# Key sums taken with the key eviction, the value bias folded into the output bias, and a new order of the work

### Which function is being tuned?

```python
# x: (16, 256, 256), ctx: (16, 77, 256); 16 heads of 16
def cross_attention(q, k, v):
    qh = split_heads(q @ Wq + bq)
    kh = split_heads(k @ Wk + bk)
    vh = split_heads(v @ Wv + bv)
    attn = sparsemax(einsum('bhqd,bhkd->bhqk', qh, kh) * 16 ** -0.5)   # each row sums to 1
    out = einsum('bhqk,bhkd->bhqd', attn, vh)
    return merge_heads(out) @ Wo + bo

x = x + cross_attention(layernorm(x), ctx, ctx)
# FFN: one shared expert and 8 experts, all computed, the top 2 weighted by a sigmoid
x = x + moe(layernorm(x))       # each expert: square(relu(x @ w1.T)) @ w2.T
```

### What was edited?

The key eviction is split into one ACT instruction for each batch and half, and each also accumulates the sum of what it writes into the 78th column; the DVE reduction that did this is gone. The values leave PSUM by a plain ACT copy and no longer by a DVE addition of the value bias. Instead TensorE multiplies the value bias, spread to 128 columns, with Wo once, and DVE adds the product to the output bias once. In `fill()` this product stands behind the first values. The load of x of batch 0 moves from first on its queue to fourth, behind Wq, Wk and the transposed x of batch 0. The order of `fill()` and of `turn()` is written anew on four engines (ACT, PE, DVE and POOL); the `turn()` of all of them begins at another point of the cycle. One excerpt, of PE's `fill()`, stands for these.

```diff
-        bv_sb = sb("bv_sb", [NK, D])
+        bv_sb = sb("bv_sb", [P, KC])
...
-            sp.dma_start(x_sb[:, 0], x[0].rearrange("(t p) d -> p t d", p=P)).then_inc(x_loaded[0], 16)
             sp.dma_start(wq_sb[:], chunked(wq)).then_inc(q_loaded, 16)
             sp.dma_start(wk_sb[:], chunked(wk)).then_inc(k_loaded, 16)
             load_direct(0)
+            sp.dma_start(x_sb[:, 0], x[0].rearrange("(t p) d -> p t d", p=P)).then_inc(x_loaded[0], 16)
...
             def new_keys(b):
-                pool.wait_ge(keys_summed.sem, keys_summed.at(b // 2))
+                pool.wait_ge(k_taken.sem, k_taken.at(b // 2))
...
             def new_residual(b, p):
                 if b == 0:
-                    pool.wait_ge(o_loaded, 16 * 2)
+                    pool.wait_ge(bias_whole, 1)
...
             def pair_keys(i):
                 act.wait_ge(k_done.sem, k_done.at(i))
                 for c in range(KC):
-                    last = act.activation(kT[:, c, 2 * i:2 * i + 2, 0:NK],
-                                          h_ps[:, 1, c, 0:2 * NK].rearrange("p (b n) -> p b n", b=2),
-                                          ACT.Identity, bias=bk_sb[:, c:c + 1])
+                    for j in range(2):
+                        last = act.activation(kT[:, c, 2 * i + j, 0:NK], h_ps[:, 1, c, j * NK:(j + 1) * NK],
+                                              ACT.Identity, bias=bk_sb[:, c:c + 1],
+                                              accum_out=kT[:, c, 2 * i + j, NK:NK + 1])
                 last.then_inc(k_taken.sem, 1)
+
+            def take_values(i):
+                act.wait_ge(v_done.sem, v_done.at(i))
+                act.activation(v_all[:, 2 * i:2 * i + 2, :], y_ps[0:NK], ACT.Copy).then_inc(v_taken.sem, 1)
...
+            def turned_bias():
+                pe.wait_ge(o_loaded, 16 * 2)
+                pe.wait_ge(bv_loaded, 16)
+                pe.wait_ge(v_taken.sem, v_taken.at(0))
+                for k in range(KC):
+                    last = pe.matmul(y_ps[:, 0, :], bv_sb[:, k:k + 1].broadcast_to([P, P]), wo_sb[:, k, :],
+                                     start=(k == 0), stop=(k == KC - 1))
+                last.then_inc(bias_turned, 1)
...
-            def pair_values(i):
-                dve.wait_ge(v_done.sem, v_done.at(i))
-                dve.tensor_tensor(v_all[:, 2 * i:2 * i + 2, :], y_ps[0:NK],
-                                  bv_sb[:].rearrange("p (o d) -> p o d", o=1).broadcast_to([NK, 2, D]),
-                                  ALU.add).then_inc(v_taken.sem, 1)
-
-            def key_sums(i):
-                dve.wait_ge(k_taken.sem, k_taken.at(i))
-                dve.tensor_reduce(kT[:, :, 2 * i:2 * i + 2, NK], kT[:, :, 2 * i:2 * i + 2, 0:NK], AX.X, ALU.add
-                                  ).then_inc(keys_summed.sem, 1)
+            def whole_bias():
+                dve.wait_ge(bias_turned, 1)
+                dve.tensor_tensor(bo_sb[:], bo_sb[:], y_ps[:, 0, :], ALU.add).then_inc(bias_whole, 1)
...
                 direct_product(0, 0)
                 pair_keys(0)
                 direct_product(0, 1)
-                pair_context(1)
                 direct_bias(0, 0)
                 direct_bias(0, 1)
                 new_scores(0, 0)
+                pair_values(0)
+                new_scores(0, 1)
                 raw_queries(0, 0)
-                new_scores(0, 1)
+                pair_context(1)
                 raw_queries(0, 1)
                 raw_queries(1, 0)
+                turned_bias()
                 raw_queries(1, 1)
-                pair_values(0)
+                pair_values(1)
```

More of the change, by code:

```diff
@@ L585, in fill @@
                 subtract(3, 1, 1, 1)
+                new_keys(4)
                 late_rstd(2)
@@ L598, in fill @@
                 subtract(4, 0, 0, 1)
+                new_residual(4, 0)
                 new_rstd(5)
+                new_keys(5)
                 subtract(4, 0, 1, 0)
                 subtract(4, 0, 1, 1)
+                late_rstd(3)
+                subtract(4, 0, 2, 0)
+                subtract(4, 0, 2, 1)
+                late_pick(3)
+                late_weight_roots(3)
+                subtract(4, 0, 3, 0)
             def turn(b, p, q, ahead, new, mid, late, old, aged):
-                if late:
-                    new_keys(b - 2)
                 if old:
[L607 to L617, removed]
                     subtract(b - 3, q, 3, 1)
@@ L632, in turn @@
                     subtract(b - 2, p, 1, 1)
+                if mid:
+                    new_rstd(b - 1)
+                if old:
+                    late_rstd(b - 3)
+                if late:
+                    subtract(b - 2, p, 2, 0)
+                    subtract(b - 2, p, 2, 1)
+                if old:
+                    late_pick(b - 3)
+                    late_weight_roots(b - 3)
+                if late:
+                    subtract(b - 2, p, 3, 0)
             fill()
@@ L860, in fill @@
                 direct_queries(1, 1)
-                pair_context(4)
+                pair_keys(3)
+                take_values(3)
                 new_scores(1, 1, 0)
                 take_raw(9)
-                pair_keys(3)
+                pair_context(4)
                 sign_or_relu(0, 0, 3, 0)
+                new_scores(1, 1, 1)
                 sign_or_relu(0, 0, 3, 1)
+                pair_context(5)
                 pair_keys(4)
-                pair_context(5)
-                new_scores(1, 1, 1)
+                take_values(4)
+                take_raw(10)
+                new_sums(2, 0)
                 sign_or_relu(1, 1, 0, 0)
+                take_values(5)
+                pair_context(6)
+                new_squares(2, 0)
                 mid_attention(0, 0)
-                take_raw(10)
-                pair_context(6)
                 pair_keys(5)
-                new_sums(2, 0)
                 sign_or_relu(1, 1, 0, 1)
@@ L901, in fill @@
                 late_turned(0, 0, 1)
+                sign_or_relu(1, 1, 2, 0)
                 sign_or_relu(1, 1, 2, 1)
+                late_sigmoids(0)
+                take_values(7)
                 pair_keys(7)
-                late_sigmoids(0)
+                new_scores(2, 0, 0)
                 old_shared(0)
-                new_scores(2, 0, 0)
                 late_roots(0)
+                new_sums(3, 1)
                 sign_or_relu(1, 1, 3, 0)
+                new_squares(3, 1)
+                sign_or_relu(1, 1, 3, 1)
+                new_scores(2, 0, 1)
+                store_root(3, 1)
                 old_square(0, 0)
-                sign_or_relu(1, 1, 3, 1)
+                mid_attention(1, 0)
                 old_square(0, 1)
-                new_scores(2, 0, 1)
-                mid_attention(1, 0)
+                mid_attention(1, 1)
+                sign_or_relu(2, 0, 0, 0)
+                late_pieces(1, 0, 0)
                 old_square(0, 2)
[L915 to L920, removed]
                 late_pieces(1, 0, 1)
@@ new lines, in fill @@
+                late_turned(5, 1, 1)
+                late_sigmoids(5)
+                sign_or_relu(6, 0, 2, 0)
+                sign_or_relu(6, 0, 2, 1)
+                old_square(4, 4)
+                old_square(4, 5)
+                spread_root(7)
+                scaled_bias(7)
+                old_square(4, 6)
+                sign_or_relu(6, 0, 3, 0)
+                late_roots(5)
+                sign_or_relu(6, 0, 3, 1)
+                old_square(4, 7)
+                new_scores(7, 1, 0)
@@ L1136, in turn @@
+                new_scores(7, 1, 1)
+                old_square(4, 8)
+                mid_attention(6, 0)
+                old_shared(5)
+                mid_attention(6, 1)
+                old_square(5, 0)
+            def turn(b, p, q, ahead, new, mid, late, old, aged):
+                if new:
+                    sign_or_relu(b, p, 0, 0)
                 if ahead:
                     new_sums(b + 1, q)
-                    new_squares(b + 1, q)
-                if late:
-                    old_square(b - 2, 0)
@@ L1141, in turn @@
-                if new:
-                    sign_or_relu(b, p, 0, 0)
                 if mid:
                     late_pieces(b - 1, 0, 0)
-                    late_pieces(b - 1, 0, 1)
-                if late:
-                    old_square(b - 2, 1)
                 if new:
@@ L1150, in turn @@
                 if mid:
+                    late_pieces(b - 1, 0, 1)
                     late_pieces(b - 1, 0, 2)
                     late_pieces(b - 1, 1, 0)
+                if late:
+                    old_square(b - 2, 1)
+                if mid:
                     late_pieces(b - 1, 1, 1)
                     late_pieces(b - 1, 1, 2)
+                if ahead:
+                    new_squares(b + 1, q)
+                if mid:
                     late_heads(b - 1)
@@ L1157, in turn @@
                     sign_or_relu(b, p, 1, 0)
-                if ahead:
-                    store_root(b + 1, q)
```

(185 more changed lines are left out.)

686 lines of the change are left out of this document (282 added, 404 removed).

### What does the profiler show before the change?

One profiled execution on the slowest core, in us unless ns is written; L12 is line 12 of the kernel. 1 busy time (PEld: TensorE's weight loads), 2 busy tenths in 40 slices (PEclk: granted clock), 3 DMA queues, 4 the chain that ended last, 5 costly groups with the idle time before them and its releaser, 6 DMA issues. The chain is left out here.

```text
span 821.0 us, 14162 instructions
## 1 busy us (share of the span) xinstructions
PE 749.7 (91%) x4468; PEld 607.1 (74%) x4468; DVE 600.9 (73%) x1577; ACT 513.2 (63%) x1016; POOL 546.9 (67%) x632
## 2 busy tenths in 40 slices
PE   5998787899799999999899999899898999999998
PEld 4776576678587877777787777777787777778887
DVE  1788568778777878887888788887888787883211
ACT  2566658566657676867666666767666666665311
POOL 1657585768778877868686778778686878583200
PEclk9999898999999999999999999999999999999999
DMA  9670021100311111211120201211120101101010
GB/s 243 220 249 8 20 58 22 65 17 11 72 46 48 38 48 27 79 33 66 22 84 15 83 7 23 79 33 66 24 70 27 59 15 15 53 14 65 2 64 14
DMA packets 51916, 45.20 MB, mean 55 GB/s; under 512 B 26209, under 2 KB 47742, under 8 KB 49790
## 3 DMA queue, kind: packets, MB, share of 16 engines
q1 hardware_dynamic: 46401, 41.84, 16.6%
q10 hardware_dynamic: 5437, 2.43, 1.8%
HBM read 36.55 MB, written 6.44 MB: 52 GB/s over the span
## 5 line engine op out<-in xcount | busy, mean ns | idle before, releaser
L441 POOL TENSOR_TENSOR over<-S,tau 128x1232 f32<-128x1232 f32 x128 | 287.5, 2261 | 93.6 <-DVE tau L1894 89.3
L1372 PE MATMUL h_ps<-x1nT,w_sb 128*128 128x256 f32 x1152 | 291.7, 389 | 13.4 <-DVE g L2019 13.3
L1385 PE MATMUL y_ps<-w_sb,hid 128*128 128x256 f32 x1152 | 281.7, 382 | 4.1 <-ACT hid L826 4.1
L1372 PEld LDWEIGHTS h_ps<-x1nT,w_sb 128*128 128x128 f32 x1152 | 213.0, 192 | 51.5 <-DVE g L2019 19.5
L1385 PEld LDWEIGHTS y_ps<-w_sb,hid 128*128 128x128 f32 x1152 | 214.4, 190 | 39.7 <-ACT hid L826 8.4
L1858 DVE TENSOR_REDUCE fsum<-over 128x16 f32<-128x1232 f32 x96 | 137.1, 1429 | 29.3 <-POOL over L441 28.3
L764 ACT ACTIVATE signs<-over 128x1232 bf16<-128x1232 f32 x96 | 117.9, 1228 | 43.8 <-POOL over L441 42.9
L826 ACT ACTIVATE hid<-g 128x512 f32<-128x512 f32 x144 | 89.6, 624 | 81.8 <-PE y_ps L1385 62.3
L2019 DVE SCALAR_TENSOR_TENSOR g<-h_ps,sw_all 128x512 f32<-128x512 f32 x128 | 86.7, 685 | 71.8 <-PE h_ps L1372 43.4
L441 POOL TENSOR_TENSOR attn<-S,tau 128x1232 f32<-128x1232 f32 x32 | 71.6, 2253 | 28.7 <-DVE tau L1905 28.7
L1851 DVE MAX8 top<-S 128x8 f32<-128x77 f32 x512 | 74.8, 224 | 10.1 <-ACT S L754 10.1
(11 more groups left out here) (136 smaller groups left out, 939.7 us busy)
## 6 DMA issues: line engine op xcount, KB each, us to landing
sw_all<-sw_scratch SPq DMA_DIRECT2D x16, 1024.0 KB, 4.7
x_sb<-in_x SPq DMA_DIRECT2D x16, 256.0 KB, 2.8
w_sb<-in_w SPq DMA_DIRECT2D x4, 1024.0 KB, 6.5
out_y<-wk_sb SPq DMA_DIRECT2D x16, 256.0 KB, 2.2
g<-in_x_turned SPq DMA_DIRECT2D x8, 256.0 KB, 3.3
q_raw<-q_scratch SPq DMA_DIRECT2D x8, 256.0 KB, 4.9
root_all<-root_scratch ACTq DMA_DIRECT2D x14, 128.0 KB, 3.1
x1nT<-in_x_turned SPq DMA_DIRECT2D x5, 256.0 KB, 5.8
```

Source lines behind the costliest of these rows:

```text
L441: return pool.tensor_tensor(dst, S[:, p, t, :, 0:NK], tau[:, p, t].rearrange("p (h o) -> p h o", o=1).broadcast_to([P, NH, NK]), ALU.subtract)
L1372: last = pe.matmul(h_ps[:, i % 2, c, :], w1_sb[:, e, k, c * P:(c + 1) * P], x1nT[:, p, k, :], start=(k == 0), stop=(k == KC - 1))
L1385: last = pe.matmul(y_ps[:, t, :], hid[:, i % 2, c, t * P:(t + 1) * P], w2_sb[:, e, c, :], start=(i == 0 and t == 0 and c == 0), stop=(i == ...
```

### How fast was the old version?

| | before |
|---|---|
| median of 3 runs | 822.46 us (820.42 to 822.84) |
| the profiled execution's own time | 822.8 us |
| its span | 821.0 us |
| PE busy | 749.7 us, 91% |
| DVE busy | 600.9 us, 73% |
| POOL busy | 546.9 us, 67% |
| ACT busy | 513.2 us, 63% |
| DMA, mean | 55 GB/s |

### Faster or slower?

The edit saved 2.3% of the run time.

The changed kernel takes 802.97 us (median of 3; 801.7 to 803.79), before 822.46 us: a ratio of 0.977 with a 95% interval of 0.974 to 0.980. The profiled execution has a span of 802.0 us, 19.0 us less. The forecast of a faster kernel holds; its size does not, and its range (806 to 826 us) misses the time.

A forecast was written before the change was run, and what follows sets the result against it. The prediction took TensorE to bound the kernel. It summed 3 to 5 us less idle time, 1 to 2 us of clock and 1 us from the turns to about 6 us less: 816 us, 8 times in 10 between 806 and 826 us.

The forecast's parts named there:

- TensorE bounds the kernel: Whole kernel: TensorE is busy 749.7 of 821.0 us, nearly all of it stays; only idle stretches and clock can give time.
- Idle time lies mostly in the filling stage: Three windows between 60 and 160 us: 17.3 us of TensorE idle time, with the clock at 0.93, 0.84 and 0.91.
- 9 us freed on VectorE bring batches 0 to 2 forward by 3 to 5 us: Filling stage: removing value evictions (5.4 us) and key sums (3.7 us) brings attention forward; TensorE's idle time falls as much.
- A denser TensorE wins back 1 to 2 us of clock: Filling stage: with less idle time, TensorE regains 1 to 2 us through a higher granted clock.
- The later load moves the start by less than 1 us: Kernel start: loading x of batch 0 later shifts the start by less than 1 us either way.
- The new turn is nearly the old one rotated: 1 us won: Repeating turns: waits are spread over ten or more places; between 3 us won and 2 us lost, 1 us won likeliest.
- ScalarE's 12 us more will mostly fit: Filling stage: copies and key evictions add up to 5.4 + 7 us; ScalarE has 5 to 7 us idle per 20.
- The rival of 828 us: ScalarE's extra work delays normalisation in three or four batches; the new turn loses 0.3 us each time; slower: 0.17.

### Why was the prediction right in its direction and wrong in its size?

The main cause of the measured 19.5 us is the new order of the repeating turns. In each turn one loop closes: GpSimd subtracts tau from the scores, ScalarE works on the difference, VectorE steps tau, four times for a batch; after a fifth subtraction the next batch follows. The new order shortens this loop from 45.6 to about 43.8 us a batch: 12.5 of 19.0 us of span lie between batches 7 and 14. Nearly all of that is one stretch, from the first to the second group of subtractions, 12.5 us before and 10.6 after (in all turns from batch 7 on but one). In the old order two VectorE instructions of this stretch start just behind a GpSimd subtraction and stand until it ends. Undoing only the place of one batch's row sums and squares on ScalarE brought the stretch back to 12.45 us and the kernel from 803.0 to 813.5 us. The forecast had the sign right, but by luck: the parts that it rested on, taken alone, made the kernel slower (826.1 us).

- **"TensorE bounds the kernel."** Wrong where it mattered. TensorE is busy 91% over the whole, but in the repeating turns it does 42.5 us of work in a turn of 45.6 us. The turn is the sum of the stretches between GpSimd's groups of subtractions, and each stretch ends when tau is there or GpSimd itself is free. Moving VectorE's gating earlier took away TensorE's longest wait, 1.4 us a turn, and left most turns at 45.6 us (825.0 us).
- **"Idle time lies mostly in the filling stage."** Wrong: the three windows I read (60 to 100 and 120 to 160 us) held 17.3 us and the whole first 160 us 31.9 of TensorE's 71.3 idle us, while 3.1 us idle in each of some nine turns make 28 us. I had the rows of those waits before me and counted them as scattered.
- **"9 us freed on VectorE bring batches 0 to 2 forward by 3 to 5 us."** Not borne out. With the new evictions, copies, bias product and load alone, in the old order, the kernel took 826.1 us, half a per cent more than before, and the way from the first score eviction of batch 0 to the eviction of its attention heads took 68.2 us; the kernel before and five others with its operations and its filling stage need 63.6 to 65.1 us. In the changed kernel it takes 63.3 us, so the new order of the filling stage makes up for the loss; what it would bring without the named parts was not tried. The changed kernel has 4.8 of its 19.0 us by the heads of batch 7; no run says which part of the change they come from.
- **"A denser TensorE wins back 1 to 2 us of clock."** Not seen: the granted clock was 0.93, 0.84 and 0.91 in the three windows and is 1.00, 0.74 and 0.91 now; the mean over the span went from 0.99 to 0.987.
- **"The later load moves the start by less than 1 us."** Not contradicted: the first score eviction starts at 18.72 instead of 19.89 us, but five other kernels with the old load and the old filling stage have it between 18.99 and 22.44 us, so these 1.2 us are within the scatter.
- **"The new turn is nearly the old one rotated: 1 us won."** This is the term of the sum that failed: it measured 12.5 us over seven turns. I weighed the moves by how many calls lie between producer and consumer. What decided was whether two VectorE instructions start just ahead of a GpSimd subtraction or just behind it (0.16 and 0.49 us, or 2.17 and 2.48 us) and when ScalarE takes the sign. With only two moves on ScalarE, which let both slip ahead, the old kernel went to 816.1 us and 44.6 us a turn.
- **"ScalarE's 12 us more will mostly fit."** Held in the changed kernel: the key evictions with their sums occupy 10.6 us where the old ones took 5.3, the eight copies 4.7 us, and ScalarE's busy time rose by 5.8 us net. The rival of 828 us did not come about there, and its sum was not worked out: 0.3 us in nine turns are 2.7 of its 5.5 us, and the delays of the normalisation had no size. Whether the work put on ScalarE is part of the half per cent that the named parts alone lost was not separated.

What of it is shown: that the loop sets the pitch, the time from one turn to the next (two moves on ScalarE took 1.0 us off the first stretch and 1.0 us off the turn; the gating moved earlier took away a wait of TensorE and nothing off the turn; the sums put first again in the changed kernel lengthened both) and that starting behind a subtraction costs 2 us (with the new order of the turns on the old operations both cases occur in one program, at stretches of 10.6 and 12.5 us, with the sign ending 3.52 us into the stretch both times). Not shown alone: which further moves let the next stretch stay at 9.3 us. With ScalarE's whole order up to the heads taken over and GpSimd's statistics put behind the subtractions, the first stretch fell to 10.6 us, but the next grew from 9.6 to 11.5 us and the kernel took 850.5 us, 19 us of its loss in the two batches where the old filling stage meets the new order.

### What carries over to other kernels?

Before calling an engine with 91% busy time the bound, measure the pitch of the repeating stage (the time from one turn to the next) and look for a closed loop of waits that fills it; here it runs through three engines that are each busy 63 to 73%. In such a loop look for instructions whose duration jumps from one occurrence to the next: here that was an instruction held by another engine, and a call moved on a third engine can release it. A move in one queue must be followed through everything that waits behind it in the others, as one run here shows: with tau ready 2 us earlier, GpSimd's queue held row statistics ahead of the subtraction, and the kernel took 829.6 us, 8 us more than before.

### What was not expected of the hardware?

A VectorE instruction of two elements a partition, with two inputs in SBUF, took 2.17 us when it started 0.10 us behind a GpSimd subtraction of 2.25 us, and 0.16 us when it started 0.12 us ahead of it. The other side pays too: a subtraction that starts 0.1 us behind the fold takes 2.50 us instead of 2.25. Summed over five turns, VectorE's busy time was 187.4 us with these holds and 174.5 us in the changed order, with the same 486 instructions: part of a busy share can be waiting.
